# An eight-layer mixing block on eight cores: the first feed-forward layer in plain fp32, a fused weight product transposed, the rotation summed on TensorE, more dummy products, quantizing steps in another order

## The chip, the cores and the metric

The kernel runs on the 8 cores of one Trainium2 chip. Each core computes 128 of the 1024 rows of the result alone; nothing is exchanged. The metric is the device time in microseconds (us) of the slowest core. Before the change the median of 3 runs is 254.61 us (254.1 to 255.01).

## What is computed

Batch 4, 256 tokens, width 256, a context of 256 x 64 per batch entry. Eight residual layers, each after a layer norm:

```
x = x + attention-like map with softmax              (L0)
x = x + MoE, 16 experts of 176, top 4, + shared 704  (L0 ffn)   plain weights, silu
x = x + attention, 16 heads, rotation on q and kv    (L1)
x = x + ternary-weight, int8-activation FFN, 1024    (L1 ffn)   quantized in the kernel
x = x + top-k adjacency                              (L2)
x = x + 8 small experts of 16, top 2                 (L2 ffn)
x = x + attention, 16 heads, no rotation on q        (L3)
x = x + MoE like the first                           (L3 ffn)
```

Each layer needs the whole row of the layer before, so the norm between two layers is a chain: VectorE statistics, GpSimd power, VectorE scaling, TensorE transposes (L410), ScalarE copy to `XT` (L1070), and then the first product of the next layer.

## The kernel before

Every engine has one program, written by hand, and runs it in order; semaphores tie them. TensorE's order is that of the calls in its block, and what stands between two calls waits for both.

**First FFN** (`ffn(0)`). 3520 hidden columns are 7 groups of 512 (`NG`). Weights come by SyncE's queue through a ring of 4 slots (`ringGU` for gate and up, 1 MB a group; `ringD` for down). Of each group a product with gate and one with up are made, silu and a score are applied (`hidden`), the result is transposed (L544) and multiplied with the down weights (L552). Group 0 and group 2 of the last FFN are in `WHOLE`: plain fp32 from the ring (`gate_up_whole`, L512, 4 matmuls, which the trace shows as 8 records). The others are split (`gate_up_split`, L534, 12 matmuls): ScalarE casts the weights to a high part (`high`, L1099), GpSimd and VectorE subtract it for the low part (L1283, L1292, L865), and three products of parts are summed. A ring slot of a split group is free when its low parts are made, of a whole group when its up product is done (`matrices_read`).

**First attention** (`attention(0)`). 8 pairs of heads in a software pipeline over steps t: scores of pair t-2 (L626), `wide(t)` (L597), `narrow(t-1)` (L610), every second step the queries of a head group (L585), transposes of t-3 (L638), `weighted` of t-4 (L648), `output` of t-5 (L656). VectorE multiplies by cosine and sine (`rope`, L931 and L932), GpSimd adds the two (L1306, `rope_done`), `narrow` reads the sum. VectorE also takes row maxima (L939), scales the exponentials (`norm`, L946 and L947) and, by `QUANT_AT`, quantizes the three weights of the next layer, three passes each (L912, L914, L916) once ScalarE (`magnitudes`), TensorE (`weight_sum`) and VectorE (`weight_scale`) have their scales.

**Fused products.** The attention layers don't multiply by each weight; products of weights are made ahead, in steps `(g, part)` for the four head groups g, put by hand into stretches of other layers (`fuse`; `FUSE_NORM`, `FUSE_HIDDEN` and so on). For the second attention a group has part 0 (L441, to `TF`), part 1 (L445, to `PF`), part 2 (L452, to `GF`) and part 3 (L457, `GF` x `Wq`, 8 matmuls of 64 columns, to `MF`). Each result lies in a bank (`FUSE_BANKS`) until ScalarE has copied it; a part that reads an earlier part's copy waits for it.

**Quantized layer** (`quantized`): the activations are quantized (VectorE, `XQ`), transposed (L709), multiplied (L716), quantized again (`hq`, L1020 to L1024), transposed (L725) and multiplied (L731). Then come the adjacency (VectorE only), the small experts (L739, L742, transposed `a2` L747, L749) and the second attention (L614). `keep_clock(n)` (L417) issues n/2 products that nobody reads.

Of the kernel before, what the change touches and what calls it, by code (L numbers as in the profile page):

```python
# [14 lines left out]
F32 = mybir.dt.float32  # L15
# [76 lines left out]
def build(nc, a, out, stages=8):  # L92
    ctx = ExitStack()
    with ctx:
# [82 lines left out]
        WB = (rF[:, 2, 1024:2048].bitcast(BF16), rF[:, 2, 0:1024].bitcast(BF16), WBdown[:, :])  # L177
# [6 lines left out]
        GF = sb("GF", [P, HG, C])  # L184
        MF = sb("MF", [P, KD, H * C])
# [35 lines left out]
        r1 = take(4 * P)[0:CH, :].rearrange("p (e f s) -> p e f s", e=2, f=2)  # L221
        r2 = take(4 * P)[0:CH, :].rearrange("p (e f s) -> p e f s", e=2, f=2)
        qr = take(8 * P)[0:CH, :].rearrange("p (q e f s) -> p q e f s", q=2, e=2, f=2)
# [46 lines left out]
        def expw(l, t):  # L270
# [4 lines left out]
                      [(0, 0), (0, 1), (0, 2), (0, 3), (1, 0), (1, 1), (1, 2), (1, 3), (2, 0), (2, 1), (2, 2), (2, 3), (3, 0), (3, 1), (3, 2), (3, 3)])  # L275
# [3 lines left out]
        FUSE_NORM, FUSE_HIDDEN, FUSE_DOWN, FUSE_EXPERTS, FUSE_QUERIES = range(4), range(4, 8), range(8, 13), range(13, 15), range(15, 16)  # L279
        FUSE_BANKS = [((5, 7), (7,))[part] for g, part in FUSE_STEPS[0]] + \  # L280
                     [((5 + 2 * (g % 2),), (7 - 2 * (g % 2),), (5, 7), (5 + 2 * (g % 2),))[part] for g, part in FUSE_STEPS[1]]

        WQ_ORDER = (2, 1, 0)
# [18 lines left out]
        def _(sp):  # L302
# [29 lines left out]
            def gate_up_group(f, g):  # L332
                last = last_in_slot(f, g)
                if f == 1 and g < 2:
                    sp.wait_ge(sem("wq_ready"), 3)
                elif f == 1 and g == 2:
                    sp.wait_ge(sem("q_gu"), 4)
                elif last >= 0:
                    matrices_read(last)
# [42 lines left out]
            a_weights(0, 2)  # L382
            a_weights(0, 3)
            for m in WQ_ORDER[1:]:
                quantized_weights(m)
# [17 lines left out]
        def _(pe):  # L403
# [15 lines left out]
            def fuse(l, some):  # L419
                for n in some:  # L420
# [1006 lines left out]
```

## Time and profile before

| | |
|---|---|
| median of 3 runs | 254.61 us |
| the profiled execution, its own time | 255.88 us |
| span of its slowest core (core 5) | 254.3 us, mean granted clock 0.913 |
| the other cores | 250.1 to 253.8 us |
| busy on core 5 | TensorE 84%, VectorE 54%, ScalarE 42%, GpSimd 26% |
| the chain that ended last | PE 66%, DVE 11%, issue 10%, ACT 9% |

PE is TensorE's matmuls, DVE VectorE, ACT ScalarE, POOL GpSimd. Busy is the time in which an engine had an instruction, not the time in which it was needed. The granted clock is 1.00 at 2.4 GHz and 0.50 at 1.2 GHz.

### The profile page before, as it was taken

To read this page: it belongs to the slowest core of one execution; us is meant where nothing else is said; L and a number is where in the kernel's file an instruction comes from. 1 tells how busy PE (TensorE), PEld (TensorE's weight loads), DVE (VectorE), ACT (ScalarE), POOL (GpSimd) and SP (SyncE) were. 2 spreads that over 40 slices of the span, in tenths; PEclk is the share of its full clock that TensorE was granted. 3 is DMA by queue.
4 is the path that set the end of the run, shared out by engine and by line. 5 is a ranking of instruction groups with operands and counts; after the bars stand their busy time and mean duration, and the time that the engine had idled before them with its cause. 6 is when DMAs were issued, how large, how long until landed. Compare 5 with 4: busy or idle time off the path is not lost.

```text
span 254.3 us, 4369 instructions; the slowest of 8 cores (250.1 to 254.3 us)
## 1 busy us (share of the span) xinstructions
PE 212.9 (84%) x1257; PEld 155.1 (61%) x1257; DVE 138.3 (54%) x365; ACT 106.5 (42%) x239; POOL 65.1 (26%) x56
## 2 busy tenths in 40 slices
PE   0976989999977799767678697779898988899995
PEld 0553567878765676544454576548555657668884
DVE  2443799575412688987763605023168633785720
ACT  2234856561314455622425222433266531826420
POOL 1015539570002422330000001005207000655500
PEclk9999999999999999999795769555599999999999
DMA  5999999999999999540080900000400400026400
GB/s 94 296 316 347 307 327 307 318 327 325 337 322 330 325 333 254 139 147 0 0 304 30 329 4 0 0 1 3 139 26 4 165 0 3 1 79 211 126 0 21
DMA packets 8615, 41.94 MB, mean 165 GB/s; under 512 B 1104, under 2 KB 1936, under 8 KB 6416
## 3 DMA queue, kind: packets, MB, share of 16 engines
q1 hardware_dynamic: 8592, 41.66, 51.3%
q8 instruction: 11, 0.18, 0.3%
q14 instruction: 12, 0.10, 0.1%
HBM read 41.53 MB, written 0.13 MB: 164 GB/s over the span
## 4 chain that ended last, share of the span: by engine, by line
PE 66%; DVE 11%; issue 10%; ACT 9%; POOL 1%; DMA 1%; DVEq 1%; ACTq 0%; POOLq 0%
PE banks L534 10%; PE banks L552 10%; PE banks L457 5%; PE banks L417 4%; PE banks L445 4%; PE banks L626 3%; PE banks L544 3%; PE banks L656 3%; PE banks L648 3%; PE banks L614 2%; PE banks L585 2%; PE banks L441 2%; PE banks L638 2%; ACT WGr L1099 2%; ACT WORK L1202 1%
## 5 line engine op out<-in xcount | busy, mean ns | idle before, releaser
L534 PE MATMUL banks<-WGr,XTr 128*128 128x512 f32 x144 | 37.3, 409 | 0.1
L534 PEld LDWEIGHTS banks<-WGr,XTr 128*128 128x128 f32 x144 | 27.0, 189 | 6.5 <-issue 0.7
L1313 POOL TENSOR_TENSOR rstd<-vare,minus_half 128x1 f32<-128x1 f32 x9 | 4.9, 548 | 101.5 <-DVE vare L773 94.3
L1099 ACT CAST WGr<-ringGU 128x1024 fp32r<-128x1024 f32 x24 | 24.3, 1047 | 10.3 <-PE banks L534 5.5
L1283 POOL TENSOR_TENSOR WGr<-ringGU,WGr 128x1024 fp32r<-128x1024 f32 x12 | 28.4, 2369 | 0.7 <-ACT WGr L1099 0.4
L552 PE MATMUL banks<-ringD,WORK 128*128 128x256 f32 x112 | 26.2, 379 | 0.0
L1292 POOL TENSOR_TENSOR WGr<-ringGU,WGr 128x512 fp32r<-128x512 f32 x12 | 17.9, 1492 | 26.2 <-ACT WGr L1099 26.2
L1202 ACT ACTIVATE WORK<-banks,WORK 128x256 f32<-128x256 f32 x32 | 14.9, 473 | 20.3 <-DVE WORK L939 19.7
L552 PEld LDWEIGHTS banks<-ringD,WORK 128*128 128x128 f32 x112 | 20.3, 190 | 2.3
L947 DVE TENSOR_SCALAR WORK<-WORK 128x256 f32<-128x256 f32 x32 | 18.5, 579 | 3.4
L1306 POOL TENSOR_TENSOR WORK<-WORK 96x256 f32<-96x256 f32 x16 | 11.5, 740 | 33.9 <-DVE WORK L932 33.9
L939 DVE TENSOR_REDUCE WORK<-banks 128x2 f32<-128x512 f32 x16 | 11.0, 690 | 14.7 <-PE banks L626 13.2
L879 DVE SCALAR_TENSOR_TENSOR WORK<-banks,score,WORK 128x176 f32<-128x176 f32 (+12 forms) x46 | 14.5, 373 | 4.4 <-PE banks L534 2.8
L626 PE MATMUL banks<-keys,queries 64*128 64x256 f32 x64 | 12.3, 459 | 5.4 <-ACT queries L1194 5.2
L865 DVE TENSOR_TENSOR WGr<-ringGU,WGr 128x512 fp32r<-128x512 f32 x10 | 13.4, 1341 | 4.8 <-ACT WGr L1099 4.7
L417 PE MATMUL banks<-keys 128*128 128x256 f32 x42 | 13.9, 473 | 0.0
L457 PE MATMUL banks<-GF,rawA 128*128 128x64 f32 x64 | 11.7, 359 | 2.3 <-ACT GF L1087 2.3
L457 PEld LDWEIGHTS banks<-GF,rawA 128*128 128x128 f32 x64 | 11.4, 271 | 2.8 <-issue 2.7
L638 PE MATMUL banks<-ident,WORK 128*128 128x128 f32 x64 | 10.1, 281 | 3.2 <-DVE WORK L947 2.2
L445 PE MATMUL banks<-rawB 128*64 128x256 f32 x64 | 10.3, 450 | 2.0 <-ACT rotated L1079 2.0
L1164 ACT COPY WORK<-banks 128x512 f32<-128x512 f32 x14 | 8.2, 584 | 9.0 <-PE banks L544 8.9
L656 PE MATMUL banks<-PF,WORK 128*128 128x256 f32 x32 | 11.6, 452 | 0.1
(202 smaller groups left out, 361.1 us busy)
## 6 DMA issues: line engine op xcount, KB each, us to landing
ringGU<-in_w SPq DMA_DIRECT2D x14, 1024.0 KB, 8.6
ringD<-in_w SPq DMA_DIRECT2D x14, 512.0 KB, 10.4
rawB<-in_B SPq DMA_DIRECT2D x4, 960.0 KB, 22.9
rawB<-in_B SPq DMA_DIRECT2D x4, 896.0 KB, 11.7
rawA<-in_A SPq DMA_DIRECT2D x4, 896.0 KB, 13.2
ringGU<-in_w1ffn SPq DMA_DIRECT2D x3, 1024.0 KB, 16.7
rawA<-in_Wq SPq DMA_DIRECT2D x4, 512.0 KB, 9.1
rawA<-in_Kq SPq DMA_DIRECT2D x4, 384.0 KB, 10.1
```

What stands on the lines that cost most here:

```text
L417: mm(bank[:, 0:S], keys[:, 0:P], keys[:, :], start=True, stop=True)
L445: last = mm(bank[(q % 2) * C:(q % 2 + 1) * C, (q // 2) * D:(q // 2 + 1) * D], rKv[:, g, q, :], rWo[:, g, q, :], start=True, stop=True)
L457: last = mm(bank[:, (k * HG + q) * C:(k * HG + q + 1) * C], rWq[:, a_slot(l, g), q, k * P:(k + 1) * P], GF[:, q, :], start=True, stop=True)
L534: last = mm(bank[:, :], XTr[:, x, k, :], WGr[:, m % 2, y, w, k * GW:(k + 1) * GW], start=(k == 0 and x + y == 0), stop=(k == KD - 1 and x ...
L552: last = mm(PB[6][:, 0:D], HT[:, n % 2, q * P:(q + 1) * P], ringD[:, ring_slot(f, g), q * D:(q + 1) * D], start=(g == 0 and q == 0), stop= ...
L626: last = mm(score_banks(l, t)[:, e, :], Q2[own, n % 2, :], keys[own, :], start=True, stop=True)
L656: mm(PB[6][:, 0:D], CCT[:, n % 2, :], PF[:, t, :], start=(t == 0), stop=(t == PAIRS - 1)).then_inc(sem("y_done"), 1)
L947: last = v.tensor_scalar(expw(l, t)[:, e, :], expw(l, t)[:, e, :], einv[:, n % 2, e:e + 1], None, ALU.mult)
L1099: sc.copy(WGr[:, m % 2, 0, w, :], ringGU[:, ring_slot(f, g), w * KD * GW:(w + 1) * KD * GW]).then_inc(sem(("gate_high", "up_high")[w]), 1)
L1202: sc.activation(expw(l, t)[:, e, :], score_banks(l, t)[:, e, :], ACT.Exp, bias=nmx[:, n % 2, e:e + 1], accum_out=esum[:, n % 2, e:e + 1]). ...
L1283: g_.tensor_tensor(WGr[:, m % 2, 1, 1, :], ringGU[:, ring_slot(f, g), o:2 * o], WGr[:, m % 2, 0, 1, :].bitcast(F32), ALU.subtract)\
L1292: g_.tensor_tensor(WGr[:, m % 2, 1, 0, GW:2 * GW], ringGU[:, ring_slot(f, g), GW:2 * GW], WGr[:, m % 2, 0, 0, GW:2 * GW].bitcast(F32), ALU ...
```

## The change

- `WHOLE` now holds all seven groups of the first FFN. Their casts and low parts are gone from ScalarE, VectorE and GpSimd; the adjacency's two activations move to group 2, the load of the silu table ahead of the groups.
- `rope` on GpSimd is gone. Both products of `rope` are double-buffered, and `narrow` multiplies the cosine and the sine part with the same weights and sums in the bank: 8 matmuls for 4.
- Part 3 of the fused steps is computed the other way round (4 matmuls of 256 columns with `GF` stationary, copied to `MFT`) and a part 4 turns it back with 4 transposes. The order of steps is interleaved, with other banks, two steps (`FUSE_DRAIN`) move into the first attention, and the last fill steps behind `wide(1)`.
- Quantizing: order of the weights 0, 1, 2 instead of 2, 1, 0, one step earlier, the nine passes at t = 2 to 8 instead of 3 to 11; slot 3 holds the results, so the second FFN's first three ring loads wait for the passes.
- Dummy products: n/2 of them by the numbers in the diff: 3 for 1 ahead of `a2`, 5 for 2 ahead of the second attention's norm, 2 for 1 in each of its first three steps, 2 behind the quantized layer's down product for 2 ahead of its transposes. The router's chain on VectorE has fewer dependent steps.

```diff
-WARM_ATTENTION_NORM = (12, 4)
-WARM_QUANTIZED_HIDDEN = 4
-WARM_EXPERTS_HIDDEN = 2
-WARM_FIRST_PAIRS = 2
+WARM_ATTENTION_NORM = (12, 10)
+WARM_DOWN_NORM = 4
+WARM_EXPERTS_HIDDEN = 6
+WARM_FIRST_PAIRS = 4
-MAGNITUDES_AT = (1, 3, 5)
-SUMS_AT = (2, 4, 6)
-QUANT_AT = ((3, 4, 5), (6, 7, 8), (9, 10, 11))
+MAGNITUDES_AT = (0, 2, 4)
+SUMS_AT = (1, 3, 5)
+QUANT_AT = ((2, 3, 3), (4, 5, 6), (7, 8, 8))
-WHOLE = ((0, 0), (1, 2))
+WHOLE = tuple((0, g) for g in range(NG)) + ((1, 2),)
...
+                      [(0, 0), (0, 1)] + [(g + n, part) for g in range(NHG) for n, part in ((0, 2), (1, 0), (0, 3), (1, 1), (0, 4)) if g + n < NHG])
...
-        FUSE_NORM, FUSE_HIDDEN, FUSE_DOWN, FUSE_EXPERTS, FUSE_QUERIES = range(4), range(4, 8), range(8, 13), range(13, 15), range(15, 16)
+        FUSE_DRAIN, FUSE_NORM, FUSE_HIDDEN, FUSE_DOWN, FUSE_EXPERTS, FUSE_QUERIES = range(2), range(2, 7), range(7, 12), range(12, 17), range(17, 19), range(19, 20)
...
+                    elif part == 3:
+                        pe.wait_ge(sem("fuse_copied"), fuse_step(l, g, 2) + 1)
+                        for q in range(HG):
+                            last = mm(bank[(q % 2) * C:(q % 2 + 1) * C, (q // 2) * D:(q // 2 + 1) * D], GF[:, q, :], rWq[:, a_slot(l, g), q, :],
+                                      start=True, stop=True)
                     else:
-                        pe.wait_ge(sem("fuse_copied"), fuse_step(l, g, 2) + 1)
+                        pe.wait_ge(sem("fuse_copied"), fuse_step(l, g, 3) + 1)
                         for k in range(KD):
-                            for q in range(HG):
-                                last = mm(bank[:, (k * HG + q) * C:(k * HG + q + 1) * C], rWq[:, a_slot(l, g), q, k * P:(k + 1) * P], GF[:, q, :],
-                                          start=True, stop=True)
+                            for t in range(HG // 2):
+                                last = tr(bank[:, (2 * k + t) * P:(2 * k + t + 1) * P], MFT[:, t, k * P:(k + 1) * P], ident[:, :])
...
-                    if u == NHG - 1:
-                        pe.wait_ge(sem("w_scaled"), 1)
+                    sums = sum(at < 2 * (u - 1) for at in SUMS_AT)
+                    if sums:
+                        pe.wait_ge(sem("w_scaled"), sums)
...
-                        pe.wait_ge(sem("rope_done"), t + 1)
-                        for f in range(2):
-                            for e in range(2):
-                                last = mm(PB[2][e * C:(e + 1) * C, 0:P], RF[:, 2 * t + e, f, :], qr[:, t % 2, e, f, :], start=(f == 0), stop=(f == 1))
+                        pe.wait_ge(sem("rope_read"), t + 1)
+                        for r in range(2):
+                            for f in range(2):
+                                for e in range(2):
+                                    last = mm(PB[2][e * C:(e + 1) * C, 0:P], RF[:, 2 * t + e, f, :], (r1, r2)[r][:, t % 2, e, f ^ r, :],
+                                              start=(r + f == 0), stop=(r + f == 2))
...
+                pe.wait_ge(sem("fuse_copied"), FUSE0[1] + FUSE_NORM[-1] + 1)
...
                 fuse(1, FUSE_HIDDEN)
-                keep_clock(WARM_QUANTIZED_HIDDEN)
+                pe.wait_ge(sem("fuse_copied"), fuse_step(1, 2, 0) + 1)
...
                 fuse(1, FUSE_DOWN)
+                keep_clock(WARM_DOWN_NORM)
...
-                link(v.reciprocal(rinv, rsum))
-                link(v.tensor_scalar(pk[:, :], pr[:, 0:E], rinv, None, ALU.mult))
-                remaining(pk[:, :], E, 0, TOPK)
+                v.tensor_scalar(gexp, pr[:, E:EX], 1.0, None, ALU.add)
+                v.reciprocal(rinv, rsum)
+                remaining(pr[:, 0:E], E, 0, TOPK)
...
                 fuse(0, FUSE_FIRST)
-                gate_up_high(0, 1)
```

TensorE's order from the end of the first attention into the quantized layer, before (L656 the last outputs, L698 the adjacency's transposes, L709 those of `XQ`, L417 dummies):

```order
L656 MATMUL banks<-PF,WORK 128x256 x2
L441 MATMUL banks<-rawA,rawB 64x128 x8
L445 MATMUL banks<-rawB 64x256 x4
L452 MATMUL banks<-rawB,rotated 128x64 x4
L457 MATMUL banks<-GF,rawA 128x64 x8
L698 MATMUL banks<-ident,A 128x128 x2
L709 MATMUL banks<-identb,WORK 128x128 x2
L716 MATMUL banks<-ringGU,WORK 128x512 x8
```

And with the change (L662 the last outputs; L451, L440, L455, L444, L461 are parts 2, 0, 3, 1 and 4; L706, L717 and L725 the three last rows above):

```order
L662 MATMUL banks<-PF,WORK 128x256 x2
L451 MATMUL banks<-rawB,rotated 128x64 x4
L440 MATMUL banks<-rawA,rawB 64x128 x8
L455 MATMUL banks<-rawA,GF 64x256 x4
L444 MATMUL banks<-rawB 64x256 x4
L461 MATMUL banks<-ident,MFT 128x128 x4
L706 MATMUL banks<-ident,A 128x128 x2
L717 MATMUL banks<-identb,WORK 128x128 x2
L725 MATMUL banks<-ringGU,WORK 128x512 x8
```

What moved: the product of 8 matmuls of 64 columns is 4 of 256 and 4 transposes, and another part stands between each part and the one that reads its copy. The same five parts (of the next groups) follow L725, and once more the down product; before, four parts and two dummies followed L716, and five parts the down product.

TensorE's order in the small experts up to the second attention, before (L739 and L742 the router and the experts' product, L747 the transposed `a2`, L410 the next norm's transposes):

```order
L739 MATMUL banks<-mixing,XT 128x8 x2
L742 MATMUL banks<-mixing,XT 128x128 x2
L445 MATMUL banks<-rawB 64x256 x4
L452 MATMUL banks<-rawB,rotated 128x64 x4
L417 MATMUL banks<-keys 128x256
L747 MATMUL banks<-ident,a 128x128
L749 MATMUL banks<-mixing,a2T 128x256
L457 MATMUL banks<-GF,rawA 128x64 x8
L417 MATMUL banks<-keys 128x256 x2
L410 MATMUL banks<-ident,XN 128x128 x2
```

And with the change (L750, L753, L758, L760 and L409 are the layer's own, L416 the dummies):

```order
L750 MATMUL banks<-mixing,XT 128x8 x2
L753 MATMUL banks<-mixing,XT 128x128 x2
L451 MATMUL banks<-rawB,rotated 128x64 x4
L455 MATMUL banks<-rawA,GF 64x256 x4
L416 MATMUL banks<-keys 128x256 x3
L758 MATMUL banks<-ident,a 128x128
L760 MATMUL banks<-mixing,a2T 128x256
L461 MATMUL banks<-ident,MFT 128x128 x4
L416 MATMUL banks<-keys 128x256 x5
L409 MATMUL banks<-ident,XN 128x128 x2
```

What moved: ahead of `a2` stand part 2, part 3 and three dummies for part 1, part 2 and one; ahead of the next norm four transposes and five dummies for part 3 and two.

## Rows read from the trace of the kernel before

**Rows 1.** Stretches of core 5: length, busy time of each engine, granted clock, DMA share.
```profile
67.00:128.00 61.00, 47.80 (x380) 34.93 (x378) 39.96 (x76) 24.70 (x70) 12.08 (x17) 0.97 0.68 210
128.00:162.00 34.00, 27.20 (x195) 20.26 (x194) 14.32 (x46) 10.79 (x23) 1.64 (x3) 0.74 0.34 123
162.00:178.00 16.00, 13.10 (x51) 9.96 (x51) 4.06 (x14) 5.60 (x13) 3.71 (x4) 0.50 0.01 2
```

**Rows 2.** Timeline at the norm ahead of the quantized layer and in it.
```profile
132.65 0.42 DVE L993 TENSOR_SCALAR WORK<-WORK 128x128 bf16<-128x128 f32 x2
134.69 0.42 PE L709 MATMUL banks<-identb,WORK 128*128 128x128 bf16 x2
135.76 3.57 PE L716 MATMUL banks<-ringGU,WORK 128*128 128x512 bf16 x8 [0.65 <-DVE WORK L998]
143.74 0.75 DVE L1024 TENSOR_SCALAR WORK<-WORK 128x512 bf16<-128x512 f32 x2
149.83 1.06 PE L725 MATMUL banks<-identb,WORK 128*128 128x128 bf16 x8
```

**Rows 3.** Timeline of the norm ahead of the small experts and in that layer.
```profile
158.12 0.41 DVE L778 TENSOR_SCALAR XN<-X,mv,rstd 128x256 f32<-128x256 f32 x1 [0.80 <-POOL rstd L1313]
163.36 0.99 PE L739 MATMUL banks<-mixing,XT 128*128 128x8 f32 x4 [1.77 <-ACT XT L1070]
166.86 0.35 DVE L1048 SCALAR_TENSOR_TENSOR a<-a,small,score 128x128 f32<-128x128 f32 x1
170.42 0.42 PE L747 MATMUL banks<-ident,a 128*128 128x128 f32 x1
```

**Rows 4.** The chain that ended last, in order of time: start, length, what.
```profile
39.89 2.79 PE banks L534 x12
152.37 1.02 PE banks L441 x16
153.40 0.89 PE banks L445 x8
155.20 0.68 PE banks L452 x8
222.36 3.44 PE banks L512 x8
240.67 0.44 PE banks L544 x4
```

**Rows 5.** Timeline of the first FFN.
```profile
20.48 1.99 ACT L1099 CAST WGr<-ringGU 128x1024 fp32r<-128x1024 f32 x2
23.74 5.92 PE L512 MATMUL banks<-ringGU,XT 128*128 128x512 f32 x8
33.09 0.63 PE L544 MATMUL banks<-ident,WORK 128*128 128x128 f32 x4 [0.65 <-DVE WORK L879]
50.90 2.00 ACT L1099 CAST WGr<-ringGU 128x1024 fp32r<-128x1024 f32 x2 [0.53 <-DMA ringGU<-in_w]
```

**Rows 6.** Timeline of the first attention.
```profile
110.41 0.69 DVE L939 TENSOR_REDUCE WORK<-banks 128x2 f32<-128x512 f32 x1 [0.24 <-DVE ringGU L912]
113.13 0.90 DVE L947 TENSOR_SCALAR WORK<-WORK 128x256 f32<-128x256 f32 x1
113.16 1.45 POOL L1306 TENSOR_TENSOR WORK<-WORK 96x256 f32<-96x256 f32 x2 [4.34 <-DVE WORK L932]
117.91 0.35 DVE L947 TENSOR_SCALAR WORK<-WORK 128x256 f32<-128x256 f32 x1
123.08 0.63 PE L638 MATMUL banks<-ident,WORK 128*128 128x128 f32 x4 [2.18 <-DVE WORK L947]
128.22 0.42 DVE L972 TENSOR_TENSOR X<-X,banks 128x256 f32<-128x256 f32 x1 [1.52 <-PE banks L656]
```

**Rows 7.** Timeline in the first attention (half a pair's `narrow`) and at the head of the last FFN.
```profile
99.17 0.66 PE L610 MATMUL banks<-WORK,rotated 96*64 96x128 f32 x8
221.74 0.63 PE L544 MATMUL banks<-ident,WORK 128*128 128x128 f32 x4 [1.04 <-DVE WORK L879]
```

More of the change, by code:

```diff
@@ L220, in build @@
         QH = take(2 * HG * P).rearrange("p (q h s) -> p q h s", q=2, h=HG)
-        r1 = take(4 * P)[0:CH, :].rearrange("p (e f s) -> p e f s", e=2, f=2)
-        r2 = take(4 * P)[0:CH, :].rearrange("p (e f s) -> p e f s", e=2, f=2)
-        qr = take(8 * P)[0:CH, :].rearrange("p (q e f s) -> p q e f s", q=2, e=2, f=2)
+        r1, r2 = (take(8 * P)[0:CH, :].rearrange("p (q e f s) -> p q e f s", q=2, e=2, f=2) for _ in range(2))
         Ex = take(4 * S).rearrange("p (q e l) -> p q e l", q=2, e=2)
@@ L382, in _ @@
             a_weights(0, 2)
+            quantized_weights(WQ_ORDER[1])
             a_weights(0, 3)
-            for m in WQ_ORDER[1:]:
-                quantized_weights(m)
+            quantized_weights(WQ_ORDER[2])
             for g in range(NHG):
@@ L665, in attention @@
                         wide(t)
+                    if l == 0 and t == 1:
+                        fuse(0, FUSE_FILL)
                     if 0 <= t - 1 < PAIRS:
@@ L679, in attention @@
                         output(t - 5 - l)
+                    if l == 0 and t == PAIRS + 1:
+                        fuse(1, FUSE_DRAIN)
                     if l == 0 and t in SUMS_AT:
@@ L968, in attention @@
                     for n, steps in enumerate(QUANT_AT):
-                        if l == 0 and t in steps:
-                            weights_quantized(WQ_ORDER[n], steps.index(t))
+                        for step, at in enumerate(steps):
+                            if l == 0 and t == at:
+                                weights_quantized(WQ_ORDER[n], step)
                 dve.wait_ge(sem("y_done"), base + PAIRS)
@@ L1088, in fuse @@
                                            PB[5 + 2 * e][:, 0:2 * C].rearrange("p (t c) -> p t c", t=HG // 2))
+                    elif part == 3:
+                        last = sc.copy(MFT[:, :, :].rearrange("p t d -> p (t d)"), bank[:, :])
                     else:
@@ L1156, in ffn @@
                     if next_split(f, g):
-                        if f == 0:
-                            high(f, next_split(f, g), 0)
                         high(f, next_split(f, g), 1)
+                    if (f, g) == (0, 2):
+                        adjacency()
                     if g >= 1:
@@ L1225, in attention @@
                         exps(t - 2)
+                    if l == 0 and t == 1:
+                        fuse(0, FUSE_FILL)
                     if l == 0 and 0 <= t - 1 < PAIRS:
@@ L1238, in attention @@
                         magnitudes(WQ_ORDER[n:n + 1])
+                    if l == 0 and t == PAIRS + 1:
+                        fuse(1, FUSE_DRAIN)
                     if l == 1 and t == SPLIT_AT:
@@ L1298, in ffn @@
                         up_low(g)
-            def rope():
-                for t in range(PAIRS):
-                    pool.wait_ge(sem("rope_read"), t + 1)
-                    if t >= 2:
-                        pool.wait_ge(sem("qc_done"), t - 1)
-                    for f in range(2):
-                        last = g_.tensor_tensor(qr[:, t % 2, :, f, :], r1[:, :, f, :], r2[:, :, 1 - f, :], ALU.add)
-                    last.then_inc(sem("rope_done"), 1)
             def norms(some):
@@ L1317, in _ @@
             norms(range(3))
-            ffn(0, range(NG))
-            norms(range(3, 4))
-            rope()
-            norms(range(4, 8))
+            norms(range(3, 8))
             ffn(1, range(2))
```

70 lines of the change are left out of this document (33 added, 37 removed).

## The prediction

> **What bounds the kernel now.** I read the chain that ended last first. It is 66% TensorE, but a chain through a full in-order queue says little about which work is needed, so I went on to the stretches, then to the timeline of each norm, asking there which engine comes last. The stretches part the kernel in three. The FFNs are TensorE at work: in the first, the only wait after the start is 0.65 us [rows 5], in the last 1.04 us [rows 7]. In the first attention TensorE is busy 47.8 of 61 us and VectorE 40 [rows 1]; the timeline shows VectorE back to back, its row maximum at 110.41 waiting for nothing but its own quantizing pass [rows 6]. Between 128 and 178 us TensorE is busy 40 of 50 us, yet at a granted clock of 0.74 and 0.50 [rows 1], and most of that is not the layers' work but fused products and dummies that stand ahead of it in the queue. There TensorE is late. `XQ` is ready at 132.65 + 0.42 = 133.07, its transposes start at 134.69: 1.6 us late. The hidden halves are ready from about 144.1, their transposes start at 149.83: 5.7 late [rows 2]. `XN` is ready at 158.53, the product with its transposes' copy starts at 163.36; the bare path (transposes, copy, hand-overs) is about 1.0 at full clock, so 3.8 are lost. `a2` is ready at 167.21, its transpose starts at 170.42: 3.2 late [rows 3].
>
> **First FFN.** Removed: the casts of 1.99 us that stand ahead of the copy to `XT` on ScalarE [rows 5]. The first product starts some 1.85 earlier. At the start it runs at half the later rate (5.92 us for what takes 3.44 at 2.4 GHz [rows 5, 4]), so 1.85 us more of it are worth 0.9; if the clock also rises one step earlier it is 1.7 more. Added: a plain group costs 3.44, a split one 2.79 [rows 4]; six groups change, one of them was partly slow already: 5 x 0.65 + 0.1 = +3.35. The wait of 0.65 [rows 5] goes, since another whole product lies over the first silu. Together +1.8, or +0.1 with the earlier clock; I take +1.0. ScalarE's moved activations (and a table load or two of 1.3 us if they need them) have no reader before the end of the FFN; VectorE and GpSimd only lose work. The ring: the last group's weights land at 50.90 [rows 5]; its product stood at 57.7 and will stand at about 61, and slots 0 and 1 are freed at most as late as before. Slot release costs nothing; if it did, a group's load of 1 MB at the measured 0.32 MB/us is 3.3 us.
>
> **First attention.** Removed: GpSimd's two additions, 1.45 us a pair between rotation and `narrow`, and what they do to VectorE: the scaling L947 takes 0.90 beside them and 0.35 alone [rows 6], with the second one (0.55) 0.75 a pair. Added: four more matmuls a pair, 8 records of `narrow` being 0.59 [rows 7] paced, so +0.6 on TensorE (4.1 to 4.7 us a pair beside queries of 1.9 every second step). VectorE's pair goes from 5.7 (between two of its row maxima, with a quantizing pass and a scale in it) to about 4.9. I worked the steps from these lengths. The start gives nothing: scores 0 stay where they are, behind the same copy. At t = 3 VectorE now has two passes (2.5 us), and the scale of the second weight stands behind them; `queries(3)` waits for it, which costs TensorE 1.5 us at t = 4 that were not there. Scores 4 come 1.4 later than before, scores 7 are 1.2 earlier, and the last transposes stand at 122.6 instead of 123.08 [rows 6], behind the two passes at t = 8. The tail from there to 128.1 took 5.0 us, mostly at 1.2 GHz; the two `FUSE_DRAIN` steps (1.02 + 0.89 [rows 4]) now fill the gap of 2.18 ahead of it, and at full clock it is 3.6. Sum -1.9, bounds +2 (the wait at t = 4 isn't made up) and -4 (0.75 a pair comes through).
>
> **Quantized layer.** The parts cost 1.02, 0.89, 0.68 at full clock [rows 4]; the new part 3 has the shape of part 1 (0.89), part 4 is four transposes (0.44 [rows 4]). Five parts are 3.9 us and, being interleaved, lose nothing to ScalarE's copies (0.4 to 0.6 each, always with 0.9 of other work over them). From the last output: parts till 4.0, adjacency 4.5, `XQ` ready at 4.9, so L716 starts at 6.0 instead of 7.6: -1.6. L716 itself is 3.57 at 1.2 GHz [rows 2], 1.8 at 2.4; VectorE's chain behind it (4.3 us to the quantized halves) covers the next five parts at full clock. All at full clock: transposes at 13.2 and the down product done at 15.2, against 24.3 before: -9.1. At half clock throughout the five parts are 7.7 us and the transposes late by 3: -4.5. I take -7.5, since the gaps that stood ahead of each drop of the clock are mostly the waits on copies that go.
>
> **Norm, experts, second norm.** Behind the down product: five parts and two dummies, 4.9 at full clock, ahead of `XN` at 6.1: -3.5; at half clock 9.6, no gain. I take -2.5. Experts: at full clock part 2, a wait of about 1 for tanh and the `GF` copy, part 3, three dummies (1.3): -2.7. At half clock the same is 9.2 from L739 to L747 instead of 7.1 [rows 3]: +1.8, nothing hides the dummies. The next norm gets 0.5 + 2.1 for 5.1 us of queue: -1.3, at half clock +0.5. I take -1.5 for both. Second attention: its first three pairs ran mostly at 1.2 GHz on this core; full clock -1.2, else +1.5 for three more dummies; -0.5. Router: two dependent steps of about 0.3 fewer, with 1.04 of waiting behind them [rows 7]: -0.5.
>
> **Sum** against the profiled execution, 255.88 us: +1.0 - 1.9 - 7.5 - 2.5 - 1.5 - 0.5 - 0.5 = -13.4, so 242.5. That execution lies 1.3 over the median; on the median it is 241.2. I say **242**, as the slowest of eight cores sets the time and each has its own luck with the clock.
>
> **Rivals.** *The clock stays low* from 128 to 178 us: the dummies then cost what they were meant to give, and the terms are +1.0 - 1.9 - 4.5 + 0 + 2.3 + 1.5 - 0.5 = -2.1: 252.5. For it: rows at 0.50 through dense stretches such as 162 to 178 [rows 1]. Against: the stretch was low with waits in it, and the new parts have more columns. 14 in 100.
> The Trainium skill, TensorE: Matmul & The Clock Gate, Part 4: PE-mode transpose, says that the full clock does not engage for transposes; by that rule part 4 would not help to hold the clock, and this rival is the outcome, 252.5.
> *The copies bind*: ScalarE has five copies and the activations where it had four; if each part waits 0.5 more, the quantized layer gives -4.5 and the norm -1, the rest as forecast: about 248. Against it, the order with a foreign part between each copy and its reader. 17 in 100.
> *A port held*: GpSimd's additions cost VectorE not the 0.75 a pair by which its scaling is longer, but their whole 1.45, in passes where the rows don't show it; seven pairs then give 4.9 more, 237. Against it: L947's 0.90 beside a 1.45 addition [rows 6]. 4 in 100.
> The Trainium skill, SBUF — State Buffer, Who interferes with whom, has this as its rule: the port pair that the two engines share is locked for the whole instruction, and the other one waits. By it the time is that rival's, 237.
> *Slower*: the first attention has longer gaps on TensorE (1.5 at t = 4) and the clock drops to 1.2 GHz inside it. A pair then takes TensorE 9.4 instead of 4.7 us; from the third such pair (+14) the whole gain is gone, with four it is about 259. For it: cut-outs of one step at about 115 us on four other cores. Against: TensorE has more work there than before. 8 in 100.
>
> **How the numbers follow.** Forecast 57, port 4, copies 17, clock 14, slower 8. The best of all bounds is about 234, the worst case of the forecast 249. From 236 to 250 holds the forecast (its own range is 236 to 248), the port's and the copies' case: 8 in 10. A measurement of this kernel tells about 0.3% (0.8 us). Faster 0.88, same 0.03, slower 0.09.
>
> **What would show it.** L725's successor, the hidden transposes, within 1 us of the last quantized half; `a2`'s transpose within 1.5 of `a2`; granted clock over 0.8 between 126 and 170; first FFN ending within 2 us of 67.0; VectorE's scaling at 0.35 throughout; the plain groups at 3.44. I am wrong if the clock row keeps its fives after 150, if TensorE waits for weights from DMA in the first FFN, or if the first attention ends after 129.

## The result and the profile after

The changed kernel takes 241.2 us (median of 4 runs, 240.99 to 241.51), the kernel before on the same chip 254.59 (254.1 to 255.01): a ratio of 0.9476, 95% interval 0.9456 to 0.9496. The forecast was 242, range 236 to 250. Ratios leave out slow executions: those at 250 us and more, in which the cores of a die were disturbed (one of e4, two each of e9 and e11, three of e10), and also two of four of e1 (242.76 and 242.9 us), two of four of e3 (245.3 and 245.8) and the profiled ones of e2 (238.99) and e10 (237.02), so that the ratios of e1, e3 and e10 rest on two executions each.

The page of the slowest core of the changed kernel:

```profile
span 239.8 us, 4332 instructions; the slowest of 8 cores (236.7 to 239.8 us)
PE 209.7 (87%) x1297; PEld 145.7 (61%) x1297; DVE 125.3 (52%) x357; ACT 97.5 (41%) x231; POOL 29.9 (12%) x28
PEclk9999999999999999999999976987999999999999
PE 72%; DVE 11%; issue 7%; ACT 6%; DMA 2%; DVEq 1%; POOL 0%; SPq 0%; ACTq 0%; POOLq 0%
```

TensorE is busy for 3.2 us less than before (209.7 for 212.9) and the span is 14.5 us shorter. The clock row is nines but for four slices. Stretches of core 1: length, busy time of each engine, granted clock, DMA share. They are the first attention, the quantized layer with its norm, the norm with the small experts, and 126 to 170:

```profile
71.70:129.00 57.30, 51.11 (x493) 38.96 (x494) 36.42 (x79) 26.57 (x76) 0.55 (x1) 1.00 0.75 230
129.00:145.40 16.40, 12.94 (x106) 8.60 (x104) 10.10 (x34) 8.59 (x17) 0.55 (x1) 0.87 0.36 135
148.60:162.30 13.70, 10.79 (x59) 8.09 (x57) 3.21 (x14) 7.13 (x15) 0.61 (x2) 0.88 0.00 1
126.00:170.00 44.00, 35.67 (x237) 24.53 (x236) 19.09 (x61) 18.71 (x42) 7.00 (x7) 0.84 0.24 82
```

Against [rows 1], the attention's TensorE does 3.3 us more in 3.7 us less, and the stretches behind it have a granted clock of 0.84 where they had 0.74 and 0.50. TensorE's timeline of the changed kernel, core 1, first at the first FFN, then from the last transposes of the attention on (start, length, instruction, wait ahead of it):

```profile
22.78 9.91 PE L515 MATMUL banks<-ringGU,XT 128*128 128x512 f32 x16
46.30 3.60 PE L515 MATMUL banks<-ringGU,XT 128*128 128x512 f32 x8
65.67 3.62 PE L555 MATMUL banks<-ringD,WORK 128*128 128x256 f32 x16
...
96.35 2.02 PE L589 MATMUL banks<-XT,rawA 128*128 128x128 f32 x16 [1.23 <-DVE wstat L913]
122.74 0.63 PE L644 MATMUL banks<-ident,WORK 128*128 128x128 f32 x4 [1.63 <-DVE WORK L955]
131.33 0.41 PE L717 MATMUL banks<-identb,WORK 128*128 128x128 bf16 x2 [0.76 <-DVE WORK L1002]
139.81 0.72 PE L734 MATMUL banks<-identb,WORK 128*128 128x128 bf16 x8 [1.39 <-DVE WORK L1033]
141.02 1.86 PE L740 MATMUL banks<-WBdown,WORK 128*128 128x256 bf16 x8 [0.49 <-ACT WORK L1268]
151.93 0.58 PE L750 MATMUL banks<-mixing,XT 128*128 128x8 f32 x4 [1.62 <-ACT XT L1079]
154.44 1.75 PE L455 MATMUL banks<-rawA,GF 128*64 128x256 f32 x8 [0.79 <-ACT GF L1096]
156.12 2.53 PE L416 MATMUL banks<-keys 128*128 128x256 f32 x6
158.49 0.27 PE L758 MATMUL banks<-ident,a 128*128 128x128 f32 x1
```

And its VectorE, the instruction that completes `a`:

```profile
155.03 0.35 DVE L1057 SCALAR_TENSOR_TENSOR a<-a,small,score 128x128 f32<-128x128 f32 x1
```

In the quantized layer TensorE no longer comes last: it waits for `XQ` (L717) and for the hidden halves (L734), where in [rows 2] both waited for it. In the experts it still comes last: `a` is ready at 155.38 and its transpose starts at 158.49.

### The profile page after: what moved, and what is told of

It reads as the page before. It is cut to its first block, busy times and chain, and to the rows that moved or that the text cites. A ratio compares the mean times of both kernels' runs of the same rounds, so it can differ in the third digit from the quotient of the medians.

```text
span 239.8 us, 4332 instructions; the slowest of 8 cores (236.7 to 239.8 us)
## 1 busy us (share of the span) xinstructions
PE 209.7 (87%) x1297; PEld 145.7 (61%) x1297; DVE 125.3 (52%) x357; ACT 97.5 (41%) x231; POOL 29.9 (12%) x28
## 4 chain that ended last, share of the span: by engine, by line
PE 72%; DVE 11%; issue 7%; ACT 6%; DMA 2%; DVEq 1%; POOL 0%; SPq 0%; ACTq 0%; POOLq 0%
PE banks L515 13%; PE banks L555 10%; PE banks L537 5%; PE banks L416 4%; PE banks L632 4%; PE banks L662 3%; PE banks L589 3%; PE banks L644 3%; PE banks L654 3%; PE banks L547 3%; PE banks L444 3%; PE banks L601 3%; PE banks L620 2%; DMA WORK<-in_first 2%; PE banks L615 2%
## 5 line engine op out<-in xcount | busy, mean ns | idle before, releaser
L515 PE MATMUL banks<-ringGU,XT 128*128 128x512 f32 x64 | 31.5, 641 | 0.0
L891 DVE SCALAR_TENSOR_TENSOR WORK<-banks,score,WORK 128x176 f32<-128x176 f32 (+12 forms) x46 | 14.5, 373 | 20.7 <-PE banks L515 19.1
L515 PEld LDWEIGHTS banks<-ringGU,XT 128*128 128x128 f32 x64 | 13.1, 208 | 13.9 <-issue 13.7
L537 PE MATMUL banks<-WGr,XTr 128*128 128x512 f32 x72 | 18.4, 406 | 0.1
L955 DVE TENSOR_SCALAR WORK<-WORK 128x256 f32<-128x256 f32 x32 | 14.0, 438 | 3.8 <-DVE WORK L954 0.5
L416 PE MATMUL banks<-keys 128*128 128x256 f32 x58 | 15.8, 418 | 0.0
L537 PEld LDWEIGHTS banks<-WGr,XTr 128*128 128x128 f32 x72 | 13.5, 188 | 3.1 <-issue 0.2
L1110 ACT CAST WGr<-ringGU 128x1024 fp32r<-128x1024 f32 x12 | 12.4, 1049 | 5.8 <-PE banks L537 5.8
L1299 POOL TENSOR_TENSOR WGr<-ringGU,WGr 128x1024 fp32r<-128x1024 f32 x6 | 14.2, 2369 | 0.4
L632 PE MATMUL banks<-keys,queries 64*128 64x256 f32 x64 | 11.6, 437 | 2.5 <-ACT queries L1208 2.5
L416 PEld LDWEIGHTS banks<-keys 128*128 128x128 f32 x58 | 11.8, 213 | 2.3 <-issue 0.8
L1178 ACT COPY WORK<-banks 128x512 f32<-128x512 f32 x14 | 8.2, 586 | 10.6 <-PE banks L547 10.5
L644 PE MATMUL banks<-ident,WORK 128*128 128x128 f32 x64 | 10.1, 281 | 2.6 <-DVE WORK L955 1.6
L662 PE MATMUL banks<-PF,WORK 128*128 128x256 f32 x32 | 11.1, 429 | 0.1
L1224 ACT COPY WORK<-banks 128x512 f32<-128x512 f32 x16 | 9.5, 593 | 2.7 <-PE banks L644 2.7
L654 PE MATMUL banks<-WORK,values 128*64 128x128 f32 x128 | 10.5, 285 | 0.0
```

The source lines that it names most:

```text
L416: mm(bank[:, 0:S], keys[:, 0:P], keys[:, :], start=True, stop=True)
L515: last = mm(bank[:, :], XT[:, k, :], ringGU[:, ring_slot(f, g), (w * KD + k) * GW:(w * KD + k + 1) * GW], start=(k == 0), stop=(k == KD - 1))
L537: last = mm(bank[:, :], XTr[:, x, k, :], WGr[:, m % 2, y, w, k * GW:(k + 1) * GW], start=(k == 0 and x + y == 0), stop=(k == KD - 1 and x ...
L632: last = mm(score_banks(l, t)[:, e, :], Q2[own, n % 2, :], keys[own, :], start=True, stop=True)
L644: last = tr(PB[7][:, (k * 2 + e) * P:(k * 2 + e + 1) * P], expw(l, t)[:, e, k * P:(k + 1) * P], ident[:, :])
L654: last = mm(PB[5][e * C:(e + 1) * C, 0:P], values[:, k, :], PT[:, n % 2, k, e, :], start=(k == 0), stop=(k == LT - 1))
```

## The experiments

Each is the changed kernel with the edit shown. The table gives the stretches between the norms' scalings: for each L789 (L778 before) the median of its starts on the eight cores, worked out from the traces, and the differences of these medians; for e11 the four undisturbed cores. The cores lie apart by the clock, so such a difference can miss the median of the cores' own stretches by as much as 1.5 (e2's second attention: 35.9 here, 34.4 by its cores), and a difference is read best from cores at the same clock.

```
                      FFN1  att1  quant experts att2   ratio  (95% interval)
before                51.6  61.0  22.5   17.3   35.9   1
after                 52.4  57.3  16.0   13.4   36.1   0.9476 (0.9456 to 0.9496)
c   control           53.2  58.0  16.5   12.9   34.7   0.9456 (0.9413 to 0.9499)
e1  old dummies       52.9  57.3  15.6   12.3   35.4   0.9398 (0.9348 to 0.9449)
e2  old product       52.8  57.3  15.6   10.7   35.9   0.9435 (0.9396 to 0.9475)
e3  old order         52.6  57.3  17.2   13.1   34.9   0.9475 (0.9433 to 0.9518)
e4  split FFN         52.0  57.5  15.6   12.9   34.7   0.9466 (0.9427 to 0.9506)
e5  rope on GpSimd    52.7  63.4  15.9   14.0   36.0   0.9683 (0.9641 to 0.9725)
e6  old quant steps   52.9  55.6  15.7   12.6   35.7   0.9397 (0.9328 to 0.9465)
e7  old sequence      52.4  58.7  20.4   15.3   34.4   0.9795 (0.9731 to 0.9859)
e8  no drain          52.7  58.7  17.3   13.2   35.6   0.9539 (0.9496 to 0.9583)
e9  = e4 + e6         52.0  55.9  15.5   13.7   35.4   0.9345 (0.9296 to 0.9394)
e10 = e9 + e2         52.0  55.9  15.4   10.3   34.4   0.9122 (0.9062 to 0.9183)
e11 = e10 + e1        51.8  55.9  15.4   10.4   36.9   0.9255 (0.9209 to 0.9300)
```

**Control.** 

> The changed kernel itself, unchanged, to have it on the same chip as its neighbours. Its comparison gave 0.9476 [0.9456, 0.9496]. Both theories expect the same here: ratio 0.944 to 0.951, 240 to 242.5 us. A value outside says how much the ratios of the variants move from one call to the next, and only a difference larger than that can be read from them.

Ratio 0.9456 (241.23 us): the two ratios of the same kernel agree to 0.002.

**The additions of the rotation back on GpSimd (e5).**
```diff
-                        pe.wait_ge(sem("rope_read"), t + 1)
-                        for r in range(2):
+                        pe.wait_ge(sem("rope_done"), t + 1)
...
+            def rope():
+                for t in range(PAIRS):
+                    pool.wait_ge(sem("rope_read"), t + 1)
```


> The changed kernel with the rope's additions back on GpSimd and one product a half on TensorE. Theory (the additions hold VectorE: the scaling at 0.90 us beside them, 0.35 without): the four scalings of a pair and the evictions slow again, the first attention goes from 57.3 us to 59 to 60 us, and the whole to 243 to 244.5 us. Rival (the attention's 3.7 us came from the clock, which stayed full to its end, and TensorE is the bound there anyway): first attention under 57.8 us, the whole within 0.7 us of the control; the second attention, which has its own additions, the same in both.

246.93 us, 5.7 above the control, more than the theory said. Core 5 of this kernel and core 1 of the control both had the full clock through their first attention:

```profile
70.80:132.00 61.20, 48.08 (x428) 35.54 (x429) 40.54 (x78) 26.04 (x75) 12.08 (x17) 1.00 0.74 232
```

```profile
70.40:127.60 57.20, 51.02 (x493) 38.91 (x494) 36.40 (x78) 26.52 (x75) 0.55 (x1) 1.00 0.82 236
```

So the edit is worth 4.0 us without the clock; with the change TensorE does 2.9 us more in it and VectorE 4.1 less. Two VectorE rows of e5, beside the GpSimd row:

```profile
106.65 0.69 DVE L947 TENSOR_REDUCE WORK<-banks 128x2 f32<-128x512 f32 x1 [0.59 <-DVE ringGU L922]
109.38 0.90 DVE L955 TENSOR_SCALAR WORK<-WORK 128x256 f32<-128x256 f32 x1
110.46 0.55 DVE L955 TENSOR_SCALAR WORK<-WORK 128x256 f32<-128x256 f32 x1
112.39 0.69 DVE L947 TENSOR_REDUCE WORK<-banks 128x2 f32<-128x512 f32 x1 [0.24 <-DVE ringGU L924]
...
109.41 1.45 POOL L1322 TENSOR_TENSOR WORK<-WORK 96x256 f32<-96x256 f32 x2 [4.64 <-DVE WORK L940]
```

From row maximum to row maximum are 5.74 us, 0.66 of it a weight's scale; the control's pair takes 4.98 from 103.73 to 108.71 with such a scale. That is 0.76 a pair, the 0.75 by which the two scalings are longer. On the seven other cores the clock fell in this attention as well: two of them have 0.97 and still 61.2 us, five have 0.87 and 63.4 to 63.8, so the median is 63.4. On those five the edit costs 2.2 us more through TensorE's rate.

**The quantizing steps back (e6).**
```diff
-MAGNITUDES_AT = (0, 2, 4)
-SUMS_AT = (1, 3, 5)
-QUANT_AT = ((2, 3, 3), (4, 5, 6), (7, 8, 8))
+MAGNITUDES_AT = (1, 3, 5)
+SUMS_AT = (2, 4, 6)
+QUANT_AT = ((3, 4, 5), (6, 7, 8), (9, 10, 11))
```


> The changed kernel with the magnitudes, sums and scalings of the three weights back one step later and more spread out. Theory (their place decides what the end of the first attention and the start of the quantized layer wait for): the wait for the scaled weight moves from step 4 back, the last scalings run into the last transposes; first attention 57.3 to 58.5 us, quantized layer 15.6 to 16.5 us, the whole 242 to 244 us. Rival (the wait only moves with its step and the rest has room on VectorE): every stretch within 0.3 us, the whole within 0.5 us of the control.

Both missed, on the other side: 239.25 us, and the first attention is 1.6 to 1.7 us shorter, at the full clock in both. The ratios' intervals overlap, the stretches don't: 55.5 to 55.7 on every core, 57.2 to 58.8 in the control. TensorE's wait for the last transposes, in the control and in e6 (core 1, core 3):

```profile
121.39 0.63 PE L644 MATMUL banks<-ident,WORK 128*128 128x128 f32 x4 [1.64 <-DVE WORK L955]
```

```profile
119.56 0.63 PE L644 MATMUL banks<-ident,WORK 128*128 128x128 f32 x4 [0.30 <-DVE WORK L955]
```

What stands ahead of the last scalings on VectorE, in the control:

```profile
115.67 1.22 DVE L922 TENSOR_SCALAR ringGU<-ringGU 128x2048 f32<-128x2048 f32 x1
117.00 1.23 DVE L924 TENSOR_SCALAR WBdown<-ringGU 128x2048 bf16<-128x2048 f32 x1
118.47 0.69 DVE L947 TENSOR_REDUCE WORK<-banks 128x2 f32<-128x512 f32 x1 [0.24 <-DVE WBdown L924]
120.78 0.35 DVE L955 TENSOR_SCALAR WORK<-WORK 128x256 f32<-128x256 f32 x1
```

In e6 the last three passes stand behind the last scaling, and the quantized layer is not longer for it (15.7 us). VectorE stands idle there anyway, 4.0 us in the control. The wait at t = 4 for the weight's scale (1.23 us in the control and after) is gone as well, but reaches the end only in part: together the two waits are 2.6 us, and 1.6 came through.

**The sequence of the fused products: order (e3), place (e8), all of it (e7).** e3:
```diff
-                      [(0, 0), (0, 1)] + [(g + n, part) for g in range(NHG) for n, part in ((0, 2), (1, 0), (0, 3), (1, 1), (0, 4)) if g + n < NHG])
+                      [(0, 0), (0, 1)] + [(g + n, part) for g in range(NHG) for n, part in ((0, 2), (0, 3), (0, 4), (1, 0), (1, 1)) if g + n < NHG])
```
with the same banks in that order. e8:
```diff
-        FUSE_DRAIN, FUSE_NORM, FUSE_HIDDEN, FUSE_DOWN, FUSE_EXPERTS, FUSE_QUERIES = range(2), range(2, 7), range(7, 12), range(12, 17), range(17, 19), range(19, 20)
+        FUSE_DRAIN, FUSE_NORM, FUSE_HIDDEN, FUSE_DOWN, FUSE_EXPERTS, FUSE_QUERIES = range(0), range(7), range(7, 12), range(12, 17), range(17, 19), range(19, 20)
```
e7 has the old sequence, banks and last product, and no products in the attention's drain:
```diff
-                      [(0, 0), (0, 1)] + [(g + n, part) for g in range(NHG) for n, part in ((0, 2), (1, 0), (0, 3), (1, 1), (0, 4)) if g + n < NHG])
+                      [(g, part) for g in range(NHG) for part in range(4)])
...
+                     [((5 + 2 * (g % 2),), (7 - 2 * (g % 2),), (5, 7), (5 + 2 * (g % 2),))[part] for g, part in FUSE_STEPS[1]]
```


> The changed kernel with the parts of a group one behind the other (2, 3, 4, then 0 and 1 of the next group), so that parts 3 and 4 stand right behind the copies that they read. Theory: two waits of 0.8 to 1.0 us in each of three stretches, TensorE late again by about that and the clock lower in it: 244 to 247. Rival (TensorE has slack there now, 0.8 to 1.4 us): within 0.5 of 241.2.

> The changed kernel with its new order, product and banks for the fused products of the second layer, but with its first two steps behind the first attention and not in its drain. Theory (undoing the order alone gave 1.6 us back in the quantized layer and undoing sequence, banks and drain together 4.4, so most of what is left is the drain): the quantized layer goes from 15.6 us to 17.5 to 19 us, the first attention gets 1 us shorter for the products that are no longer in it, unless it waits in their place, and the whole is 242.5 to 244.5 us. Rival (the banks made it, the two steps only change their place in one full row of work): quantized layer under 17 us, the whole within 1 us of the changed kernel, 240 to 242 us.

> The changed kernel with the fused products of the second layer as they were before: four parts a group one behind the other, the old last product, the old banks, none of them in the drain of the first attention. Theory (their sequence and banks made the quantized layer's 6.5 us: two steps in the drain, a copy always behind another group's product, banks of their own): the quantized layer goes from 16.0 us back to 20 us or more, more of it at half rate, the norm with the experts to 14 us or more, and the whole to 246 to 249 us. Rival (the quantizing steps and the rope made it, by giving the weights and the input earlier): quantized layer under 17.5 us and the whole under 243 us.

e7, 250.35 us and so above its theory's 246 to 249, gives 9 us of the 13.4 back: 4.4 in the quantized layer, 1.9 in the experts and 1.4 in the first attention. e3 gives back 1.2 to 1.6 there, e8 1.1 to 1.7 (its core 2, at the full clock, 16.7 against 15.6). As a whole e3 is where its rival had it, at 0.9475, the changed kernel's ratio, and its theory (244 to 247) missed: seven of its cores then had the full clock through the second attention, 34.4 us against 35.9 to 36.2 on every core of the changed kernel. e8 is at 243.22 us, in its theory's range, but its quantized layer, 17.3, falls between the theory's 17.5 and the rival's 17. What e3 and e8 cost is in these rows. First e3, core 5, then e8, core 2, then e7, core 3:

```profile
135.42 1.08 PE L455 MATMUL banks<-rawA,GF 128*64 128x256 f32 x8 [0.79 <-ACT GF L1096]
137.59 0.63 PE L461 MATMUL banks<-ident,MFT 128*128 128x128 f32 x4 [1.08 <-ACT MFT L1099]
```

```profile
121.91 0.63 PE L644 MATMUL banks<-ident,WORK 128*128 128x128 f32 x4 [3.51 <-DVE WORK L955]
126.92 1.09 PE L440 MATMUL banks<-rawA,rawB 96*64 96x128 f32 x16
```

```profile
134.67 3.06 PE L720 MATMUL banks<-ringGU,WORK 128*128 128x512 bf16 x8 [0.65 <-DVE WORK L1000]
140.67 0.66 PE L451 MATMUL banks<-rawB,rotated 64*128 64x64 f32 x8 [1.04 <-ACT PF L1086]
142.11 2.00 PE L456 MATMUL banks<-GF,rawA 128*128 128x64 f32 x16 [0.78 <-ACT GF L1089]
```

Without an order in which a foreign product covers each copy, each reader waits 0.7 to 1.1 us for ScalarE. Without the drain, the two products stand on the path behind the outputs, the wait of 1.6 us, of which they had filled the rest, is 3.5, and all eight cores' first attention is 58.6 to 58.8 us with a stretch at half rate in it; in the control this was so on four. By their stretches e3 and e8 together are some 3 us of e7's 9; the banks and the old product were not undone apart from them with the old order, so the rest is not divided.

**The first FFN split again (e4).**
```diff
-WHOLE = tuple((0, g) for g in range(NG)) + ((1, 2),)
+WHOLE = ((0, 0), (1, 2))
```
with its casts, low parts and their waits. 

> The changed kernel with six groups of the first FFN split again (casts, low parts, three products of parts, as before). By my sum the plain groups cost 1.0 us net, so this gives 240.2 (239.5 to 241), the L537 groups at 2.79 and the FFN shorter by 1. Rival (the earlier start, the earlier clock and the freed engines outweigh the longer products): 241.5 to 243.

The ratio says nothing (0.9466). The stretch is 52.0 us, and 52.0, 52.0 and 51.8 again in e9 to e11, against medians of 52.4 to 53.2 in the kernels without the edit: 0.4 to 1.2 us.

**The dummies alone (e1), the product alone (e2).** e1 sets the counts of before; e2 computes `MF` from `GF` and `Wq` in one part:
```diff
-WARM_ATTENTION_NORM = (12, 10)
-WARM_DOWN_NORM = 4
-WARM_EXPERTS_HIDDEN = 6
-WARM_FIRST_PAIRS = 4
+WARM_ATTENTION_NORM = (12, 4)
+WARM_DOWN_NORM = 0
+WARM_EXPERTS_HIDDEN = 2
+WARM_FIRST_PAIRS = 2
```
```diff
-                    elif part == 3:
...
+                            for q in range(HG):
+                                last = mm(bank[:, (k * HG + q) * C:(k * HG + q + 1) * C], rWq[:, a_slot(l, g), q, k * P:(k + 1) * P], GF[:, q, :],
+                                          start=True, stop=True)
```


> The changed kernel with the old counts of dummy products (2 and 7 ahead of the norms, 1 ahead of a2, 1 in each of the first three steps, none behind the down product). The changed kernel stands at 241.2 us. If the dummies hold the clock (my theory): the granted clock falls to 0.50 for longer between 142 and 170 us, the experts' and the second attention's first products run at 1.2 GHz, and the time is 243 to 246. If the filled waits alone had kept it (rival): the same clock, fewer dummies in the way, 240 to 241.5.

> The changed kernel with the old part 3 (8 matmuls of 64 columns, no transposes), but in the new interleaved order and banks. Theory (order and cheaper product both matter, the product by its length): 2.09 for 1.33 us a group at full clock, three groups ahead of a transposition that waits for them, and no slack there of more than 1.4, 0.8 and 0 us: 242 to 244. Rival (the shape holds the clock: 64 columns let it fall): the clock row goes back to fives as before, 246 or more.

Both theories missed. Neither edit is shown to lose anything alone, the ratios are 0.9398 and 0.9435. That e1 gains is not shown either: 238.49 and 239.77 us are in its ratio, 242.76 and 242.9 are not. In e2 the experts are down from 13.4 to 10.7, yet the slowest core moves by little: in its profiled execution four cores end at 232.4 to 233.3 and four at 236.5 to 237.2, and the metric is the slowest. The median of the cores' spans is 234.9 us, against 238.1 in the changed kernel and 237.7 in the control, some 3 us less.

**Together (e9, e10, e11).** 

> The changed kernel with two parts undone that each lost time alone: six groups of the first FFN are split again (0.4 to 0.8 us by its stretch) and the quantizing steps stand where they stood (1.7 us by the first attention). Theory (the two lie in different stretches and add): 237.5 to 239.5 us, ratio 0.932 to 0.940. Rival (what they save is lost again behind them, where the clock falls): 240 us or more, ratio above 0.942.

> The same and with the last weight product as it was before (16 products of 64 columns, no transposes). Theory (TensorE does 0.3 us less with the new one, but it is a longer chain through ScalarE, one product, a copy, four transposes, a copy, in stretches where TensorE waits for these copies): the norm with the experts 10 to 12 us, the whole 0.5 to 1.5 us below the kernel without this edit. Rival (the new product is the shorter one on the path, as its busy time says): the whole 0.3 us or more above it.

> The same and with the dummy products at their old counts (4, 0, 2, 2 in place of 10, 4, 6, 4). Theory (the clock is full nearly throughout with either count, and the added ones cost their own time where they outlast the wait they fill): norm with the experts up to 1 us shorter, the whole 0 to 1 us below the kernel without this edit. Rival (they hold the clock, as their place says): more of 142 to 170 us at half rate and the whole 1.5 us or more above it.

e9: 0.9345, as expected of two edits that add. e10: 0.9122, from executions of 232.01 and 233.19 us: the old product gives 2.2 points more, some 5.7 us, where the theory had 0.5 to 1.5. Its profiled execution, 237.02 us, is only 1.1 below that of e9, 238.16, since three of its cores stand at 234.3 to 235.5; but the median of the cores' spans is 230.3 against 235.2. So 4.9 us are the gain of a middle core, and 5.7 that of the slowest when no core is at 0.971. e11: 0.9255, so here the dummies are worth 1.3 points, 3.4 us, and the theory had the sign wrong; e10's 237.02 would lie within e11's 235.44 to 237.23, so this too holds only of executions in which none of e10's cores is at 0.971. The norm with the experts in e9 (core 3) and in e10 (core 4), which are near the longest and the shortest of each: between the scalings e9's cores take 12.1 to 14.6 us, e10's 9.3 to 11.3:

```profile
140.90:158.80 17.90, 14.40 (x67) 10.09 (x61) 5.22 (x21) 7.92 (x16) 1.24 (x3) 0.71 0.01 1
```

```profile
140.80:153.40 12.60, 10.16 (x69) 7.98 (x69) 5.20 (x21) 6.84 (x14) 1.24 (x3) 1.00 0.00 1
```

What TensorE did before it, e9:

```profile
136.14 0.72 PE L734 MATMUL banks<-identb,WORK 128*128 128x128 bf16 x8 [1.17 <-DVE WORK L1036]
141.74 0.63 PE L461 MATMUL banks<-ident,MFT 128*128 128x128 f32 x4
144.73 0.41 PE L409 MATMUL banks<-ident,XN 128*128 128x128 f32 x2 [1.50 <-DVE XN L789]
149.74 1.97 PE L455 MATMUL banks<-rawA,GF 128*64 128x256 f32 x8 [0.79 <-ACT GF L1099]
```

And e10:

```profile
136.01 0.72 PE L730 MATMUL banks<-identb,WORK 128*128 128x128 bf16 x8 [0.66 <-DVE WORK L1032]
144.61 0.41 PE L409 MATMUL banks<-ident,XN 128*128 128x128 f32 x2 [0.69 <-DVE XN L785]
149.48 0.30 PE L754 MATMUL banks<-ident,a 128*128 128x128 f32 x1 [0.53 <-DVE a L1056]
150.78 1.89 PE L456 MATMUL banks<-GF,rawA 128*128 128x64 f32 x16
```

The new product is shorter (1.03 + 0.63 us at the full clock for 2.00; by the starts of what follows, 0.87 + 0.47 for 1.93). VectorE sets the end of both stretches, so what TensorE saves becomes wait, 1.17 for 0.66 and 1.50 for 0.69, and the clock falls behind these waits (in e9 on every core, in e10 on five of eight). And in the experts the new order of steps puts a wait for `GF` and a product ahead of `a` that the old one has behind it. That part is no matter of the clock, as cores at nearly the same one show: e9's core 6 (0.86 between the scalings, 12.1 us) and e10's core 3 (0.83, 10.1 us):

```profile
148.78 1.81 PE L455 MATMUL banks<-rawA,GF 128*64 128x256 f32 x8 [0.79 <-ACT GF L1099]
152.84 0.27 PE L758 MATMUL banks<-ident,a 128*128 128x128 f32 x1
```

```profile
150.35 0.42 PE L754 MATMUL banks<-ident,a 128*128 128x128 f32 x1
```

In the first `a` is transposed 3.1 us after it is ready, in the second 0.85. So some 2 us of the difference are what stands ahead of `a`, and the rest goes with the clock. The edit changes the product and the number of parts ahead of `a` together; the new product with one part there was not run. With e11's fewer dummies the wait ahead of L409 is 1.75 and core 4's clock in 141.5 to 155.2 is 0.68. Cores of e10, span and mean granted clock:

```profile
core 0: 230.4 us, clock 1.000
core 1: 235.5 us, clock 0.971
core 2: 229.1 us, clock 1.000
core 3: 230.2 us, clock 0.993
```

Three cores (0, 2, 4) never leave 2.4 GHz to the end of the work; none of e9's, of the control's or of the changed kernel's does. The other five have the same program and nearly the same waits (core 3 0.66 and 0.68), and fell, at 146.3 to 147.5 us. Whether it is the wait or the transposes that counts isn't settled by e9 and e10, as the edit shortens the one and removes the other. e3 speaks against the transposes alone: it has all sixteen, and its cores in the profiled execution show 0.979 to 0.993, the control's 0.971 to 0.978. The Trainium skill, TensorE: Matmul & The Clock Gate, Part 4: PE-mode transpose, has it that the full clock does not engage for transposes; e9 to e10 goes that way, e3 the other, and no run put ordinary products of the same length in their place.

## Why the prediction was right, and where its steps missed

The total (-13.4 forecast, -13.4 measured between the medians) is right, but by terms of which some were off in both directions, so its exactness is luck. Undone alone, the sequence gives back 9.1 us against the control and the rotation 5.7, while the quantizing steps take 2.0 away; that is 12.8, though no run shows that the three add. Below, measured are differences of the table's stretches; by the cores' own stretches the quantized layer, the experts and the second attention have -6.7, -3.5 and -0.6.

- **First FFN**, +1.0: +0.8, and e4 gives the same from the other side. The wait ahead of the second transposes is gone, no weight is waited for, the 8 records of a plain product take 3.60, near the 3.44. Its end at 69.29 misses the 2 us around 67.0 by 0.3, since this core began 0.8 later.
- **First attention**, -1.9: -3.7. The term that was mis-sized is the tail: I let 0.75 a pair come through only in part. e5 shows 4.0 for the rotation at the same clock, e6 shows 1.6 lost to the quantizing steps, and some 1.4 are the clock, since every core of the kernel before had a fall in this stretch and the changed one none. -4.0 + 1.6 - 1.4 is -3.8, put together from different runs. The last term is in part chance: in the control, the same kernel, four cores had such a fall and 58.7 us. Both waits that I put against the change are there, 1.23 at t = 4 (forecast 1.5) and the last transposes behind two passes.
- **Quantized layer**, -7.5: -6.5. The mechanism is as forecast: TensorE waits for VectorE at L717, L725 and L734, and without the new sequence (e7) 4.4 us come back. Half of the cores had part of it at half rate; at the full clock it is 15.6, another 0.4 less.
- **Norm and experts**, -2.5 - 1.5 = -4.0: -3.9. But the marker failed: `a2`'s transpose is 3.1 us behind `a` (4.3 on four other cores), where I said 1.5. The failing step is "at full clock" for the experts; the clock was 0.88 in this stretch, part 3 took 1.75 and the three dummies 2.53, where 1.03 and 1.56 are the full clock's (in the traces of e9 and e10), which by my estimate would have put it 1.4 behind `a`. The norm gave more instead: from its scaling to the experts' first product the median core takes 2.4 us for 5.3 (-2.9, forecast -2.5), and from there to the next scaling 11.0 for 11.6 (-0.6, forecast -1.5).
- **Second attention**, -0.5: +0.2 by the table, but that comes of taking medians of starts; by the cores' own stretches it is 36.7 before and 36.1 after, -0.6, as forecast. **Router**, -0.5: -0.25. The sum of the stretches' medians is -13.0; the first layer, for which I had no term, shows +0.5 (12.4 to 12.9), which the control does not (12.3).
- **What I didn't cost at all** is the transposed product against the waits that it leaves. I added up its parts, 0.89 and 0.44, and put no price on the rest. e10 shows that beside two other edits the new product, with its place ahead of `a`, loses up to 5.7 us against the old one: some 2 by what it puts ahead of `a`, the rest together with the clock.
- **The rivals.** Two of their sums were off: with the terms given, *the copies bind* comes to -8.9, so 245.7 and not about 248, and *slower* with four such pairs to 260 and not 259. *The clock stays low* did not occur: 0.84 from 126 to 170. *The copies bind*: L717 and L734 wait for VectorE and not for copies, only `GF` in the experts is waited for, 0.79; e3 is what that rival would be, and it costs 1.6 and not 4. *Slower*: none of the changed kernel's cores had a fall inside the first attention, four of the control's had one of 1.4 us; in e5, where VectorE is slower, seven cores had it and five of them lost 2.2 us by it: the mechanism exists, its size is 2 us and not 14. *A port held*: rows of e5 show 0.76 a pair in the two scalings, while its passes take 1.21 and the control's 1.22. The Trainium skill, SBUF — State Buffer, Who interferes with whom, has the shared pair locked for a whole instruction; GpSimd's 1.45 us here are two instructions, and VectorE's two scalings lost 0.55 and 0.20 beside them. The trace agrees with waits on single instructions, and not with 1.45 lost a pair, from which I had 237.

## What to carry to other kernels

Where another engine ends a stretch, a shorter product on TensorE only lengthens its wait, and if the clock falls behind the wait, that can cost more than was saved: ask of every saving in such a stretch what then fills the place. Work that one engine can do later belongs behind the last thing that others wait for on it, as the three passes here, not as early as possible. Test parts of a change together with their neighbours undone as well: by the slowest core the old product was worth 0.5 to 1 us alone and 5.7 with two other edits, the dummies nothing that is shown with the one product and 3.4 us with the other. Look at all the cores, too: the slowest of eight shows a gain only once all eight have it, and by the middle core the old product was worth some 3 us alone and 4.9 with the others.

## What the runs showed of the hardware

In e9 the granted clock fell on every core about 1 to 4 us behind the second of two waits of TensorE, of some 1.2 and 1.5 to 1.7 us, with dense work between them. In e10, where these waits are 0.66 and 0.69 and none in this part is over 1.1, three cores kept the full clock and five fell, at 146.3 to 147.5 us: shorter waits went with fewer falls and did not rule them out. The same program falls on some cores and not on others: first attention 57.3 or 58.7 us in the control, second attention 34.4 or 37.8 to 38.1 in e10. Two scalings of VectorE lose 0.75 us beside two GpSimd additions of 1.45 us in all, and its passes of 1.2 us, which don't overlap them, lose nothing.
